# Moving the rest of the second convolution and the scaling of one image behind the statistics of the next

## The edit

In `middle`, the twelve `REST` taps stand in one piece behind all of layer 0 on TensorE, where six stood behind each of the first two groups. ScalarE scales t (`x2`) behind the eight normalised parts of n, where it did so between the evictions of layer 0. VectorE and GpSimd take the statistics of n ahead of the gate of t, and TensorE begins layer 2 behind both.

```diff
--- before.py
+++ after.py
@@ -369,12 +369,12 @@
                     rstd(n, 0, tvh)
 
             def middle(t, n):
+                if n is not None:
+                    rstd(n, 1, tvh)
                 if t is not None:
                     pool.wait_ge(glog_ready, t + 1)
                     nc.gpsimd.tensor_tensor(gexp[:, :], euler[:, :], glog[:, :], ALU.pow).then_inc(gexp_ready, 1)
                     rstd(t, 2, tvt)
-                if n is not None:
-                    rstd(n, 1, tvh)
 
             def late(t):
                 for k in range(PAIRS):
@@ -577,24 +577,18 @@
                 for g in range(4):
                     if n is not None:
                         layer0(n, g, 0)
-                    if t is not None and g == 3:
-                        group_stats(t, 2, small_t, mvt, (0,))
                     if n is not None:
                         layer0(n, g, 1)
-                    if t is not None:
-                        if g < 2:
-                            for u, k in REST[g * len(REST) // 2:(g + 1) * len(REST) // 2]:
-                                conv2(t, u, k)
-                        if g == 2:
-                            tail_logit(t)
                 if t is not None:
-                    tail_bias(t)
-                    layer2(t, 0, 0)
-                    layer2(t, 1, 0)
+                    for u, k in REST:
+                        conv2(t, u, k)
                 if n is not None:
                     group_stats(n, 1, small_h, mvh, (0,))
                 if t is not None:
-                    for k in range(2, PAIRS):
+                    tail_logit(t)
+                    group_stats(t, 2, small_t, mvt, (0,))
+                    tail_bias(t)
+                    for k in range(PAIRS):
                         layer2(t, k, 0)
                     pe.wait_ge(ext_ready, t + 1)
                     nc.tensor.transpose(small_t[0:2, 8:8 + P], ext[:, :], ident[:, :]).then_inc(ext_turned, 1)
@@ -666,6 +660,10 @@
                     dst = xt[:, at:at + GROUP, 1:SIDE + 1].rearrange("p (j c) w -> p c j w", c=4)
                     nc.scalar.activation(dst[:, c:c + 2, :, :], psum[:, 4 + c:6 + c, :].rearrange("p c (j w) -> p c j w", w=SIDE),
                                          ACT.Identity, bias=nb0[:, :]).then_inc(l0_used, 1)
+
+            def x2(t, k):
+                nc.scalar.activation(blocks(t, 2 * k, 2), blocks(t, 2 * k, 2),
+                                     ACT.Identity, scale=ad[:, 0:1], bias=ad[:, 1:2]).then_inc(x2_made, 1)
 
             def wrap(n):
                 for u in range(X_SEMS):
@@ -721,17 +719,11 @@
                         wrap(n)
 
             def middle(t, n):
-                for g in range(4):
-                    if n is not None:
+                if n is not None:
+                    for g in range(4):
                         l0_evicted(n, g)
-                    if t is not None:
-                        if g < 2:
-                            outputs(t, REST[g * len(REST) // 2:(g + 1) * len(REST) // 2])
-                        if g == 2:
-                            act.wait_ge(gate_ready, t + 1)
-                        for k in ((), (), range(0, 6), range(6, PAIRS))[g]:
-                            nc.scalar.activation(blocks(t, 2 * k, 2), blocks(t, 2 * k, 2),
-                                                 ACT.Identity, scale=ad[:, 0:1], bias=ad[:, 1:2]).then_inc(x2_made, 1)
+                if t is not None:
+                    outputs(t, REST)
                 if n is not None:
                     act.wait_ge(n_coef, n + 1)
                     for k in range(N_PARTS):
@@ -742,6 +734,10 @@
                                                  ACT.Copy).then_inc(n_made, 1)
                         nc.scalar.activation(n_stage[:, k % N_SLOTS, :, 1:SIDE + 1], blocks(n, 4 * k, 4),
                                              ACT.Identity, scale=sv_new[:, 2:3], bias=sv_new[:, 3:4]).then_inc(n_made, 1)
+                if t is not None:
+                    act.wait_ge(gate_ready, t + 1)
+                    for k in range(PAIRS):
+                        x2(t, k)
 
             def late(t):
                 for k in range(PAIRS):
@@ -821,7 +817,6 @@
                                        op0=ALU.mult, op1=ALU.add).then_inc(nb0_ready, 1)
 
             def tail_pool(t):
-                link(TAIL, V.tensor_copy(sv[:, :], sv_new[:, :]))
                 dve.wait_ge(c_used, (t + 1) * UNITS)
                 V.reduce_sum(pooled[:, 0:1], msum[:, :], AX.X).then_inc(pool_ready, 1)
 
@@ -975,29 +970,27 @@
                     V.bn_stats(bn1[:, k, :], blocks(n, 2 * k, 2)).then_inc(x1_stats, 1)
 
             def middle(t, n):
+                if t is not None:
+                    link(TAIL, V.tensor_copy(sv[:, :], sv_new[:, :]))
                 for g in range(4):
                     if n is not None:
                         l0_moments(n, g)
-                    if t is not None:
-                        if g == 1:
-                            tail_pool(t)
-                            tail_gate(t)
-                        if g == 2:
-                            tail_weights(t)
                 if n is not None:
                     aggregate(HEAD, n, x1_stats, bn1, sv_new[:, 0:2])
                     second_moment(1, sv_new, mvh)
                 if t is not None:
-                    tail_bias(t)
-                    z_extremes(t, 0)
-                    z_extremes(t, 1)
+                    tail_pool(t)
                 if n is not None:
                     group_rstd(HEAD, n, 1, 1)
                     V.tensor_copy(sv_new[:, 2:3], rs[1][:, 0:1])
                     V.scalar_tensor_tensor(out=sv_new[:, 3:4], in0=gsh[:, 0:1], scalar=-1.0, in1=rs[1][:, 0:1],
                                            op0=ALU.mult, op1=ALU.mult).then_inc(n_coef, 1)
                 if t is not None:
-                    for k in range(2, PAIRS):
+                    tail_gate(t)
+                    tail_weights(t)
+                    tail_bias(t)
+                if t is not None:
+                    for k in range(PAIRS):
                         z_extremes(t, k)
                     limits(t)
```

## The program it belongs to

```python
x = x + L0(_gn(x))   # circular 3x3 convolution, 16 to 16 channels
x = x + L1(_gn(x))
    # f = mish(conv3x3(x)) per channel, 4 features; upper half of the rows is
    # filtered with kernels made of the lower half; out = mish(conv3x3(64 -> 16))
    # gate = sigmoid(3 taps over channels of the mean of out); returns x * gate
x = x + L2(_gn(x))
    # y = leaky(W x); (y - min(y)) / (max(y) - min(y) + eps), per image and channel
x = x + L3(_gn(x))
    # gates of rows by the sign of dot products with the sum of the other half
...
def _gn(v, G=8, eps=1e-5):
    ...
    return ((g - m) / jnp.sqrt(s + eps)).reshape(v.shape)
```

## The kernel as it stood

| | |
|---|---|
| time, median of 3 (us) | 5485.02 (5471.89 to 5491.66) |
| profiled execution: time, span (us) | 5480.58, 5478.8 |
| TensorE busy | 4713.4 us (86%) |
| VectorE busy | 2480.6 us (45%) |
| ScalarE busy | 2060.8 us (38%) |
| GpSimd busy | 2529.9 us (46%) |
| granted TensorE clock, mean | 0.923 |

### One profiled run, no edit

One profiled execution on the slowest core, in us unless ns is written; L12 is line 12 of the kernel. 1 busy time (PEld: TensorE's weight loads), 2 busy tenths in 40 slices (PEclk: granted clock), 3 DMA queues, 4 the chain that ended last, 5 costly groups with the idle time before them and its releaser, 6 DMA issues.

```text
span 5478.8 us, 174440 instructions
## 1 busy us (share of the span) xinstructions
PE 4713.4 (86%) x78352; PEld 1770.9 (32%) x78352; DVE 2480.6 (45%) x4434; ACT 2060.8 (38%) x2529; POOL 2529.9 (46%) x4106
## 2 busy tenths in 40 slices
PE   3988979899798997989989898897988979899894
PEld 1332323333233332333323333332333323333231
DVE  1236263452634526354363534626345273543725
ACT  2334344342433424343343433434334243433432
POOL 3517445173551726526164460735517265361741
PEclk8998989989899998999999899898999989999996
DMA  4636647365473645737367473664736557373651
GB/s 116 176 103 171 191 110 202 100 172 164 126 209 100 181 134 141 210 94 201 103 173 196 105 204 101 170 173 122 209 100 180 139 146 210 94 199 100 172 168 34
DMA packets 592615, 821.64 MB, mean 150 GB/s; under 512 B 146752, under 2 KB 477312, under 8 KB 591872
## 3 DMA queue, kind: packets, MB, share of 16 engines
q0 software_dynamic: 222720, 471.08, 31.7%
q1 hardware_dynamic: 369152, 339.40, 22.0%
HBM read 400.40 MB, written 134.78 MB: 98 GB/s over the span
## 4 chain that ended last, share of the span: by engine, by line
PE 60%; POOL 12%; ACT 10%; DVE 9%; issue 4%; SPq 3%; DMA 2%; POOLq 0%; ACTq 0%; DVEq 0%
PE psum L459 22%; PE psum L435 15%; PE psum L409 9%; PE psum L564 8%; POOL rt L333 6%; POOL acc L352 4%; PE psum L420 3%; ACT qt L646 3%; ACT xt L694 2%; SPq L298 2%; PE psum L573 2%; ACT fb L638 2%; DVE xt L889 2%; ACT ft L627 1%; POOL near_b L345 1%
## 5 line engine op out<-in xcount | busy, mean ns | idle before, releaser
L333 POOL DMA_DIRECT2D rt<-normalised x2688 | 1517.7, 573 | 394.3 <-DMA normalised<-hs 342.3
L459 PE MATMUL psum<-near_t,w 128*32 128x512 f32 x5760 | 1512.4, 627 | 53.4 <-issue 51.4
L459 PE MATMUL psum<-near_b,w 128*32 128x512 f32 x5664 | 1516.3, 629 | 0.0
L409 PE MATMUL psum<-rt,w 30*32 30x512 f32 x11264 | 1011.7, 601 | 258.9 <-issue 115.3
L435 PE MATMUL psum<-ft,wab 32*32 32x512 f32 x33792 | 1179.0, 587 | 43.8 <-ACT ft L627 29.7
L345 POOL DMA_DIRECT2D near_b<-fb x1056 | 579.9, 567 | 1303.4 <-PE psum L459 1104.5
L799 DVE TENSOR_TENSOR ti<-psum,qt 128x2048 f32<-128x2048 f32 (+1 forms) x176 | 385.5, 2190 | 1015.7 <-PE psum L435 907.5
L638 ACT ACTIVATE fb<-psum,bcol 128x1024 f32<-128x1024 f32 (+1 forms) x352 | 378.2, 1074 | 1108.9 <-PE psum L409 1108.9
L802 DVE TENSOR_TENSOR ti<-psum,ti 128x2048 f32<-128x2048 f32 (+1 forms) x176 | 386.0, 2193 | 903.9 <-PE psum L435 800.6
L435 PEld LDWEIGHTS psum<-ft,wab 32*32 32x32 f32 x33792 | 497.8, 104 | 729.9 <-issue 449.2
L627 ACT ACTIVATE ft<-psum,bcol 128x1024 f32<-128x1024 f32 (+1 forms) x352 | 377.4, 1072 | 833.7 <-PE psum L409 833.7
(11 more groups left out here) (123 smaller groups left out, 4040.0 us busy)
## 6 DMA issues: line engine op xcount, KB each, us to landing
rt<-normalised POOLq DMA_DIRECT2D x2688, 120.7 KB
near_b<-fb POOLq DMA_DIRECT2D x1056, 128.0 KB
near_t<-ti SPq DMA_DIRECT2D x1040, 128.0 KB
xt<-x_dram SPq DMA_DIRECT2D x512, 128.0 KB
normalised<-hs SPq DMA_DIRECT2D x496, 129.0 KB, 2.6
out_dram<-xt SPq DMA_DIRECT2D x496, 128.0 KB, 4.4
out_dram<-xt SPq DMA_DIRECT2D x16, 112.0 KB, 4.3
normalised<-hs SPq DMA_DIRECT2D x16, 96.8 KB, 2.3
```

What stands on the lines that cost most here:

```text
L333: pool.dma_start(rt[32 * g:32 * g + 30, 2 * (t % 2) + s % 2, half, 0:GROUPS * PAD - 2], bass.AP(src.tensor, src.offset, [[ROW_N, 10], [1, ...
L409: last = nc.tensor.matmul(psum[32 * g:32 * g + 32, a, 0:SIDE * n], w1[row:row + 30, kind, :], rt[row:row + 30, 2 * (t % 2):2 * (t % 2) + n ...
L459: last = nc.tensor.matmul(bank[rows:rows + 32, :], w2[:, kind, tap, :], ring[:, at:at + 2, dx:dx + SIDE], start=(k == 0), stop=(k == TAPS ...
```

## Forecast, written ahead of the run

The prediction took the order of waits in fifteen joints, not one busy engine, as the bound. Gains for n were outweighed by t's later coefficients, partly absorbed to 4.5 us a joint: 15 x 4.5 = 68 us, hence 5550 us, range 5500 to 5610.

## Timing with the edit

New time over old: 1.0291, so slower.

The changed kernel takes 5646.77 us (median of 4, 5635.36 to 5647.31) where the kernel before took 5487.44 us beside it. The ratio is 1.0291, with a 95% interval of 1.0266 to 1.0315: some 160 us slower.

The account below looks back on a forecast made before the run.

Parts of the forecast that it names:

- Layer 0 ends 7.5 us sooner: TensorE, layer 0 of n: two halves of six taps leave the gaps; a 2.13 us exposed eviction replaces each, 5.29 us the first.
- The statistics and the first normalised part of n 2.7 us sooner: Chain of n: first normalised part at about 730.8 instead of 733.46 us, a gain inherited by stores and GpSimd's window loads.
- The coefficients 15 us later, the first convolution 9 us later: Chain of t: coefficients near 770.5 instead of 755.4 us; TensorE's first convolution, at 761.61 us before, begins about 9 us later.
- GpSimd absorbs it down to 4.5 us: GpSimd's six sums, begun at 773.20 us before, wait for summands from about 777 us and end some 4.5 us later.
- The pace of 1.9: GpSimd's sums: the summands they wait for were to come every 1.9 us.
- From one joint to the kernel: Fifteen joints between images: 15 x 4.5 = 68 us in all, with TensorE's idle time up to the swap letting it catch up.

## Review

### Why the prediction was wrong

The prediction said slower, by 65 us: 5550 us, within 5500 to 5610. Measured were 5646.77 us and a ratio of 1.0291 (1.0266 to 1.0315), some 160 us. The direction held, and so did the cause that was given for it, that TensorE and the sums would wait for layer 2's coefficients. The gain in layer 0 did not, and the price of a joint was 10.3 us of span instead of 4.5. A joint is where the tail of one image (t) meets the head of the next (n); there are fifteen. Times in a joint are counted from TensorE's first matmul of layer 0 of n, in the joint between the second and the third image.

**The main cause of the outcome.** The scaling of image t and its extremes stand behind the normalised parts of image n on ScalarE and VectorE. The coefficients of layer 2 so come 20.3 us later in a joint (93.9 us after the start of layer 0 instead of 73.6), and TensorE's next convolution and everything that adds layer 2's result to x wait for them. Two measurements show it. With half of the extremes, and the matmuls that feed them, left out, the changed kernel fell from 5646.77 to 5496.12 us (ratio to the whole kernel before 1.0291, then 0.9999), while the same cut made the kernel before only 0.27% faster. And the kernel before with its extremes lengthened, so that the coefficients came 17.9 us late and nothing else was moved, took 5647.56 us (ratio 1.0276). Which of the moves makes the coefficients late was not tried one by one; the chain of waits names ScalarE's, which starts to scale t only behind the eighth part of n, 66.0 us after the start of layer 0.

**Layer 0 ends 7.5 us sooner: too much.** It ended 2.9 us sooner (39.0 instead of 41.9 us to the start of the last eviction). This is the first step that failed. The sum put an exposed eviction of 2.1 us in the place of each half of the twelve taps that had stood between the groups, and left the matmuls as long as they were. In the windows of the changed kernel (length, busy time and instructions of each engine, then the granted clock, PEclk) they are not:

```profile
core 0: us, PE busy (x) PEld busy (x) DVE busy (x) ACT busy (x) POOL busy (x), PEclk, DMA share, GB/s
695.40:702.30 6.90, 6.80 (x196) 2.78 (x192) 0.00 (x0) 0.78 (x3) 0.00 (x0) 1.00 0.05 16
702.30:704.50 2.20, 0.03 (x4) 0.03 (x4) 0.00 (x0) 2.12 (x2) 0.00 (x0) 1.00 0.03 7
704.50:709.40 4.90, 4.77 (x96) 1.82 (x96) 2.47 (x4) 0.00 (x0) 0.00 (x0) 0.65 0.00 2
...
725.70:730.60 4.90, 4.89 (x96) 1.79 (x96) 2.46 (x4) 0.00 (x0) 0.00 (x0) 0.67 0.00 0
```

After the gap of 2.2 us the first half of a group takes 4.9 us at a mean granted clock of 0.65, between the two levels of 1.2 and 2.4 GHz, where it takes 3.4 us at 1.00. The third group's first half, from 715.1 to 720.0 us, likewise had 0.65. Three groups of a joint lose 4.5 us. The kernel before had the taps in two of its gaps, and behind its third, of 2.2 us, the clock stayed full too:

```profile
688.68:694.00 5.32, 5.32 (x62) 1.48 (x75) 2.47 (x4) 2.12 (x2) 0.00 (x0) 1.00 0.01 3
...
714.20:716.40 2.20, 0.30 (x2) 0.22 (x2) 1.09 (x7) 2.17 (x3) 0.55 (x1) 1.00 0.00 0
716.40:719.80 3.40, 3.39 (x97) 1.46 (x97) 2.78 (x6) 3.40 (x6) 0.00 (x0) 1.00 0.02 5
```

**The statistics and the first normalised part of n 2.7 us sooner: wrong in sign.** That part came 1.6 us later, because of those 4.5 us. With the taps put back between the groups, and everything else of the change kept, it came 2.0 us sooner than in the kernel before. That run took 5622.11 us (ratio 1.0227), so the taps' new place explains about a fifth of the loss, and the rest of the change, with the order of t's chain in it, four fifths.

**The coefficients 15 us later, the first convolution 9 us later: too small.** Measured were 20.3 and 14.2 us. Of the 5.2 us between forecast and measurement, 4.3 are the error in n, as ScalarE begins on t only behind n's last part; the other 0.9 us belong to the scaling, extremes and limits. That TensorE would wait for the coefficients instead of the loads was right.

**GpSimd absorbs it down to 4.5 us: too small a remainder.** GpSimd first issues the loads of n's windows and then adds up six summands, the results of layer 2 for six pairs of blocks. The sixth sum ended 11.6 us later. GpSimd's own loads did absorb 5 us, as said: the delay is 14.2 us at the convolution and 9.3 us at the first sum. But 9.3 us are 5.5 more than the 3.8 forecast (777 instead of 773.20 us), nearly all of it the error in the coefficients, and the summands came every 2.19 us instead of 1.9, which adds 1.5 us over five: 4.5 + 5.5 + 1.5 = 11.5, of the 11.6 us measured. Of the 7.1 us by which the end of the sums missed its forecast, 4.3 so come from layer 0, by way of n, and 1.5 from the pace. The pace of 1.9 is that of the kernel before while GpSimd was still issuing loads. Beside a running sum VectorE's additions are longer, as its timeline in the kernel before shows, first ahead of the sums and then beside them:

```profile
771.10 0.73 DVE L889 SCALAR_TENSOR_TENSOR xt<-hs,cst,xt 128x512 f32<-128x512 f32 x1
771.75 0.69 DVE L883 SCALAR_TENSOR_TENSOR hs<-hs 128x512 f32<-128x512 f32 x1
...
772.96 0.74 DVE L889 SCALAR_TENSOR_TENSOR xt<-hs,cst,xt 128x512 f32<-128x512 f32 x1
...
778.00 1.07 DVE L889 SCALAR_TENSOR_TENSOR xt<-hs,cst,xt 128x512 f32<-128x512 f32 x1
779.00 1.67 DVE L883 SCALAR_TENSOR_TENSOR hs<-hs 128x512 f32<-128x512 f32 x1
```

and in the changed kernel, where each sum starts as its summand comes and meets the next addition:

```profile
802.38 0.68 DVE L878 SCALAR_TENSOR_TENSOR hs<-hs 128x512 f32<-128x512 f32 x1
...
803.59 1.06 DVE L884 SCALAR_TENSOR_TENSOR xt<-hs,cst,xt 128x512 f32<-128x512 f32 x1
```

The addition into `xt` takes 0.74 us alone and 1.07 us beside a sum, and the leaky step (`hs<-hs`) 0.69 alone and up to 1.67 us. The Trainium skill ("SBUF — State Buffer", section "Who interferes with whom") says that a VectorE instruction with two SBUF inputs contends with a GpSimd instruction that reads SBUF; both VectorE steps have two such inputs, and the trace agrees: 0.74 and 1.07 us, 0.69 and 1.67 us. In the changed kernel the leaky step begins ahead of each sum and stays at 0.68 us.

**From one joint to the kernel: fits.** 15 x 4.5 us had to be 15 x 10.3 us, the growth of the span. A joint lost no more in the end than the sixth sum of the one shown, 11.6 us, which fits the assumption that idle time of TensorE would let it catch up with GpSimd. No run tested it.

### What to carry to other kernels

Where two images overlap, "the chain of one goes first" has a price in the other: before ordering work behind a chain, count how late it makes the first thing that the next stage waits for, and how much slack that thing had (6 us here, against 20 us of delay). To learn whether a piece of work lies on the path, leave half of it out in both kernels, or lengthen it in the kernel before: it was worth 15 us in one order and some 150 us in the other. And work that fills TensorE's short gaps is worth more than the gap, when the clock falls behind it: 2.2 us of gap cost 3.7 us here, with the slower matmuls that followed.

### What the runs showed of the hardware

The granted clock fell behind gaps of only 2.2 us on TensorE between the groups of layer 0: three times in the joint shown of the changed kernel the 4.9 us behind the gap had a mean of 0.65 to 0.67. A gap of the same length did not always do it. In the run with the taps back between the groups, the one gap left in the joint (728.0 to 730.2 us) was followed by 3.5 us at 1.00, as was the gap of the kernel before at 714.2 us, in which 0.3 us of matmuls stood; what tells them apart was not tried.

The clock also took back part of a gain. In the run with the taps put back, the coefficients came 3.55 us sooner than in the changed kernel, but the features then began with 8 us at 0.50 where the changed kernel had 4, and 1.6 us of the 3.55 were lost by the sixth sum.
